# Pairing two steps in TensorE's order, and VectorE's low part of the weights ahead of the projection remainder

**Trace summary.** How to read it: one execution, slowest core, us unless ns; L and a number is a source line. 1 busy time by engine, 2 the same in 40 slices (tenths; PEclk the granted TensorE clock), 3 DMA queues, 4 the chain that set the end, 5 groups by cost and what they waited for, 6 DMA issues and landing times.

```text
span 921.1 us, 18147 instructions
## 1 busy us (share of the span) xinstructions
PE 845.7 (92%) x6736; PEld 721.1 (78%) x6736; DVE 647.1 (70%) x1272; ACT 532.1 (58%) x889; POOL 473.5 (51%) x544
## 2 busy tenths in 40 slices
PE   5893899999999999989999999999986699779997
PEld 4782888888898888869888988888865587657786
DVE  5773468767877777667677778677798726976555
ACT  2464666666666666566666666666776255742222
POOL 5452339576765753567496667424233432347225
PEclk9996899999999999989999999999999899979999
DMA  9839886877788495558777776862661125004301
GB/s 303 188 122 313 251 226 186 229 204 234 216 230 239 145 233 146 172 164 226 227 204 219 217 213 185 243 169 47 155 203 47 47 92 183 2 1 153 122 1 47
DMA packets 81996, 156.71 MB, mean 170 GB/s; under 512 B 13042, under 2 KB 21234, under 8 KB 81778
## 3 DMA queue, kind: packets, MB, share of 16 engines
q1 hardware_dynamic: 78452, 149.25, 56.8%
q10 hardware_dynamic: 3456, 6.29, 1.9%
HBM read 83.15 MB, written 22.02 MB: 114 GB/s over the span
## 4 chain that ended last, share of the span: by engine, by line
PE 71%; DVE 12%; POOL 5%; DMA 4%; issue 4%; ACT 2%; SPq 2%; ACTq 0%; POOLq 0%; DVEq 0%
PE ps L733 10%; PE ps L721 6%; PE ps L702 6%; PE ps L703 6%; PE ps L704 6%; PE ps L692 6%; PE ps L694 5%; PE ps L693 5%; PE ps L751 4%; PE ps L752 3%; DMA craw<-in_ctxT 2%; DVE sm L1206 2%; DVE ptlo L1217 2%; PE ps L797 2%; PE ps L798 2%
## 5 line engine op out<-in xcount | busy, mean ns | idle before, releaser
L954 ACT CAST pthi<-ps 128x512 f16<-128x512 f32 x256 | 150.2, 587 | 184.6 <-PE ps L733 184.0
L515 POOL TENSOR_TENSOR clo<-craw,chi 128x512 fp32r<-128x512 f32 x124 | 162.4, 1332 | 127.4 <-DVE chi L1104 124.2
L1217 DVE TENSOR_TENSOR ptlo<-ps,pthi 128x512 f16<-128x512 f32 x256 | 173.7, 683 | 5.6 <-ACT pthi L954 5.4
L733 PE MATMUL ps<-ident,sm 128*128 128x128 f32 x1024 | 159.3, 278 | 15.7 <-DVE ptlo L1217 12.7
L702 PE MATMUL ps<-whi,chi 128*128 128x256 f32 x512 | 155.8, 304 | 6.5 <-DVE rest L1192 3.9
L948 ACT ACTIVATE sm<-sm,nb 128x1024 f32<-128x1024 f32 x128 | 147.8, 1155 | 0.2
L733 PEld LDWEIGHTS ps<-ident,sm 128*128 128x128 f32 x1024 | 117.4, 141 | 37.1 <-DVE ptlo L1217 7.5
L703 PE MATMUL ps<-whi,clo 128*128 128x256 f32 x512 | 146.4, 286 | 0.0
L704 PE MATMUL ps<-wlo,chi 128*128 128x256 f32 x512 | 146.2, 286 | 0.0
L692 PE MATMUL ps<-chi,whi 128*128 128x512 f32 x256 | 112.7, 440 | 8.8 <-DVE clo L1140 8.6
L1186 DVE SCALAR_TENSOR_TENSOR kparts<-ps,b_k,kparts 128x512 fp32r<-128x512 f32 x64 | 48.0, 750 | 87.4 <-ACT kparts L910 87.3
(11 more groups left out here) (172 smaller groups left out, 1857.0 us busy)
## 6 DMA issues: line engine op xcount, KB each, us to landing
kst<-kparts SPq DMA_DIRECT2D x384, 128.0 KB, 3.4
craw<-in_ctxT SPq DMA_DIRECT2D x128, 256.0 KB, 4.3
lora_scratch<-x_sb ACTq DMA_DIRECT2D x24, 256.0 KB, 4.7
x_sb<-in_fqT SPq DMA_DIRECT2D x24, 256.0 KB, 2.9
x_sb<-in_fsT SPq DMA_DIRECT2D x24, 256.0 KB, 3.5
x_sb<-lora_scratch SPq DMA_DIRECT2D x24, 256.0 KB, 4.6
w_scratch<-f_hi SPq DMA_DIRECT2D x24, 256.0 KB, 2.2
w_scratch<-x_sb SPq DMA_DIRECT2D x24, 256.0 KB, 2.7
```

Source lines behind the costliest of these rows:

```text
L515: nc.gpsimd.tensor_tensor(clo[:, g % 2, k], craw[:, g % 2, k], chi[:, g % 2, k].bitcast(F32), ALU.subtract).then_inc(s_c_lo, 1)
L733: mm = nc.tensor.transpose(ps[:, 4 + n % TB, ksl(y)], sm[:, h % 2, ksl(4 * t + y)], ident[:])
L954: nc.scalar.copy(pthi[:, n % PTR], ps[:, 4 + n % TB].rearrange("p (y q) -> p y q", y=4)).then_inc(pt_hi, 1)
L1217: nc.vector.tensor_tensor(ptlo[:, n % PTR], ps[:, 4 + n % TB].rearrange("p (y q) -> p y q", y=4), pthi[:, n % PTR], ALU.subtract).then_inc ...
```

**Starting point.**

| what | value |
|---|---|
| median of 3 runs | 927.14 us |
| the profiled execution's own time | 922.82 us |
| its span | 921.1 us |
| mean granted clock of TensorE | 0.972 |
| TensorE matmuls busy | 845.7 us (92%) |
| VectorE busy | 647.1 us (70%) |
| ScalarE busy | 532.1 us (58%) |
| GpSimd busy | 473.5 us (51%) |
| share of the chain that ended last: TensorE, VectorE | 71%, 12% |
| idle before the transposes (L733), in all | 15.7 us, 12.7 of it ended by `ptlo` (L1217) |
| idle before the low part (L1217), in all | 5.6 us |

**Reference program.**

```python
xn = layernorm(x)                                   # (4, 128, 512)
qh = split_heads(xn  @ Wq.T + bq)
kh = split_heads(ctx @ Wk.T + bk)                   # ctx: (4, 2048, 512)
vh = split_heads(ctx @ Wv.T + bv)
attn = einsum('bhqc,bhkc->bhqk', qh, kh) * SCALE
attn = where(mask == 0, -inf, attn)
attn = softmax(attn)
out = einsum('bhqk,bhkc->bhqc', attn, vh)
x = x + out.merged() @ Wo.T + bo
x = x + self_attention(layernorm(x))
x = x + ffn(layernorm(x))
```

**Change tried.** TensorE does the transposes of steps `n` and `n + 1` together in the even step, and the weighted products of two steps together in the odd step. On VectorE, `weights_lo(n)` stands ahead of `rest_part(m)` within a step. No instruction is added or dropped.

```diff
@@ TensorE's loop
                     score((n + LEAD) // 2)
                 if n == 0:
                     pe.wait_ge(l_ev, NW)
-                if 0 <= n < NT:
+                if n % 2 == 0 and 0 <= n < NT:
                     transposes(n)
+                    transposes(n + 1)
                 if n == QSTEP - 2:
                     tokens_transposed()
                 for m in range(KD):
@@
                 for j in range(NW):
                     if n == LSTEP[j]:
                         lora_product(j)
-                if 0 <= n - LAG < NT:
+                if n % 2 == 1 and 0 <= n - LAG - 1 < NT:
+                    weighted(n - LAG - 1)
                     weighted(n - LAG)
@@ VectorE's loop
                 for m in range(KD):
                     if n == QSTEP + 2 * m + 1:
                         queries_low(m)
-                for m in range(NTILE * NI):
-                    if tile_step(m) + 1 == n:
-                        rest_part(m)
                 if n in (NG * (NI - 1) + 8, NG * (NI - 1) + 16, NG * (NI - 1) + 24):
                     weight_hi(n % NG // 8 - 1)
                 if 0 <= n < NT:
                     weights_lo(n)
+                for m in range(NTILE * NI):
+                    if tile_step(m) + 1 == n:
+                        rest_part(m)
```

**Predicted.** The prediction took TensorE to bound the kernel where the change acts. It booked 0.11 us for each of 128 pairs, 14 us, less 1 us for collisions, and predicted 914 us, range 905 to 925 us.

**Effect.** Change in run time: -1.1%.

The changed kernel takes 916.25 us (median of 9 runs, 914.53 to 922.78) against 926.47 us (median of 9 runs, 922.1 to 928.62): a ratio of 0.9893, 95% interval 0.9868 to 0.9919, or 10.2 us less. The profiled execution of the changed kernel took 916.27 us, that of before 922.82 us, so the two traces show 6.5 of the 10.2 us.

A forecast was written before the change was run, and what follows sets the result against it.

The forecast's parts named there:

- The bound: Attention loop: TensorE bounds the kernel where the change acts, busy for 92% of the span, with 71% of the chain of waits.
- The change from transposes to projection: TensorE, each pair of steps: one such change goes, saving 0.08 us, read from first projection gap 0.31 against 0.23 us.
- The change from weighted product to transposes: TensorE, each pair: one such change goes, saving 0.03 us; four transposes take 0.39 us after a weighted product, 0.36 after a score.
- The change from projection to weighted product: TensorE, each pair of steps: one such change goes, with nothing booked for it.
- The sum: Attention loop: 0.11 us saved in each of 128 pairs of steps, 14 us in all.
- VectorE's new order: VectorE's queue: low parts done near 3.6 us, needed near 5.3 us, so over 1.5 us slack except where a normalisation joins.
- Collisions: Second group of transposes waiting for VectorE's low part where a normalisation joins, each eighth pair: 1 us taken off the gain.
- The way to the other side: VectorE's queue slips behind, later remainder delays keys and context: 0.15 us new waiting per pair, near 932 us; slower, chance 0.14.

**Why the prediction was right in its time and wrong in its sum.**

The main cause of the gain: two of the three parts of the change, each worth about half a per cent, and they add up. With VectorE's low part ahead of the remainder alone the kernel took 921.6 us (ratio 0.9931), with the weighted products of two steps joined alone 921.6 us (0.9935), with both 915.5 us (0.9869); before it took 926.5 to 927.6 us and with the whole change 916.25 us. The joined transposes, the third part, bring nothing: 916.25 against 915.5 us with and without them. Where one of the other two parts is missing they cost time: 925.4 against 921.6 us with the weighted products left apart, 926.8 against 921.6 us with VectorE's old order. The joined weighted products shorten each pair of steps on TensorE by about 0.05 us; VectorE's new order shortens waits. That the forecast of 914 us came so near is in part luck: one saving was counted that does not exist, and one was left out.

- **The bound.** The forecast said that TensorE's stream of instructions bounds the loop. Right: the order of the same instructions shortened the loop of attention steps from 598.9 to 589.8 us with the same idle time before the transposes (15.7 and 16.1 us).
- **The change from transposes to projection, 0.08 us for each of 128 pairs.** The forecast took one such change out of each pair, 10 us in all. This is the step that failed. The second projection matmul after transposes does start 0.08 us later than the rule (0.31 us behind the first, not 0.23), but the first starts 0.08 us sooner: 0.03 us behind the last transpose, where a transpose follows a transpose by 0.11 us. The sum over both gaps, 0.34 us, is that of an unbroken stream, 0.11 + 0.23 us. The forecast read one gap and not its neighbour. The experiment showed it: with VectorE's new order, the transposes joined and the weighted products left apart, a pair with two halves of key tiles did not become shorter but went from 4.85 to 4.90 us, and the kernel took 925.4 us (ratio 1.0001).
- **The change from weighted product to transposes, 0.03 us.** Right in size: the first gap inside the transposes was 0.142 us behind a weighted product and is 0.109 us inside a group of eight.
- **The change from projection to weighted product, booked at nothing.** Nearly right: its gap fell from 0.239 to 0.230 us and the sixteen weighted products together won 0.007 us. With the weighted products joined and the transposes left apart the pair takes 4.80 us; the 0.05 us are these and the item before, nearly all of them.
- **The sum.** The forecast had 0.11 us for each pair, 14 us in all. Measured over the median distances of their matmul starts, the pairs fell by 0.077 us (two key halves, 20 pairs), 0.05 us (two value halves, 20 pairs) and 0.052 and 0.064 us (mixed, 33 and 34 pairs): 6.4 us. The 13 full pairs of the last item, which project nothing, kept their median length of 2.52 us.
- **VectorE's new order, booked only as what keeps the joined transposes from waiting.** It is that, and more. With TensorE's new order alone the kernel took 926.8 us, no gain, although its pairs were as short as after the whole change: the waits for the low part between 110 and 650 us were 9.6 us against 5.2. But it also brings a gain of its own, which the forecast did not see: the low part now fills the time that VectorE spent waiting for ScalarE, the conversions of the context behind it start half a microsecond sooner, and 14 waits of TensorE's weight loads for the context's low part, 5.0 us as idle time of the loads and 2.7 us in the matmul starts, are gone. These small waits are no proof of VectorE's order in the whole change, because they are also gone with TensorE's new order alone, and half of them with only the weighted products joined. What VectorE's order shortens in every setting are the waits of the transposes for the low part: from 4.0 to 3.3 us with TensorE's old order, from 5.5 to 2.3 us with the weighted products joined, from 9.6 to 5.2 us with both joinings. In the times it is worth 5.5, 6.1 and 10.5 us there. 6.4 + 2.7 = 9.1 us is what the loop lost in the traces; the other differences of the two traces, longer waits for the low part in some pairs and a stretch of lower clock in another place, cancel.
- **Collisions, 1 us.** Right in size. The waits of the transposes for a low part rose from 4.0 to 5.2 us between 110 and 650 us. In a pair with nothing late, the second low part was written 3.3 us after the pair began and needed at 5.8 us, where the forecast had 3.6 and 5.3 us. The place of the waits was not foreseen: they come where a context quarter lands late and ScalarE stands in front of it, not where a normalisation joins. With the transposes left apart the waits are 2.3 us.
- **The way to the other side.** VectorE falling behind would have ended near 932 us. It is not what the changed kernel does; the nearest to it, the old order of VectorE with both joinings, ended at 926.8 us.

So 914 us against 916.25 us came out of a sum of which more than half was not there, 14 us where the pairs gave 6.4, and of a gain that was left out, 2.7 us of small waits in the trace and about 5 us in the medians of the runs with VectorE's order alone. The clock does not explain the difference between 2.7 and 5 us: the mean granted clock was 0.972 in those runs and in those of the kernel before. Shorter waits for the low part are the likely rest, but a single trace of each kernel does not show how large they are in the medians.

**What to carry to other kernels.**

Price a change of operation on a pipelined engine over the whole sequence, from the last start of the old run to the second start of the new one, and compare with the same instructions unbroken: a long gap on one side can be a short one on the other. When an engine with a queue in order waits for another in each round, put the work that is already possible into that wait, and look at what stands behind it in the queue, not only at the instruction that is moved. When a change has several parts, time each alone: here one of three cost nothing to leave out, and with either of the others missing it cost 4 to 5 us.

**What the runs showed of the hardware.**

- A run of projection matmuls of 512 columns pays 0.31 to 0.32 us for its first gap instead of 0.23 us, after transposes and after a weighted product. Straight behind the projection matmuls of 256 columns the first gap is 0.234 us. After transposes it is made up by the gap ahead of it (0.028 us instead of 0.109); after a weighted product, whose own gap is about 0.03 us, it is not: each such return costs the pair 0.08 us.
- In an unbroken run of twelve matmuls of 512 columns the distances settle at 0.226 to 0.227 us from the seventh on, after a first one of 0.318 us and five of 0.229 to 0.235 us. The Trainium skill, page "TensorE: Matmul & The Clock Gate", section "Back-to-back issue gap", gives about 216 ns at 512 columns for the isolated gap and about 131 ns for a sustained stream of weight loads and matmuls; here, with a weight load for each matmul, neither is reached, and the measured 0.227 us decides.
- With TensorE's order alone, a late context quarter reached TensorE through ScalarE and VectorE: 5.15 us idle before its conversion on ScalarE became 3.84 us before the transposes, and the granted clock was at its lower level (1.2 GHz) from 391.5 to 398.4 us, from inside that wait to after it.
- The same kernel before ranged from 920.5 to 930.5 us over 23 runs, and two more took 935.5 and 935.8 us: wider than the effect of each part, so the lengths of the pairs in the traces, which repeat to 0.005 us from kernel to kernel, tell the parts apart better than one time does.
